# Multiplying zeros in the last turns of an edge stage on one core

### What is the reference?

```python
q, k, v = (h @ Wq), (h @ Wk), (h @ Wv)            # 8 heads of 32
scores = einsum('ehd,ehd->eh', q[edge_dst], k[edge_src]) / sqrt(32)
m = segment_max(scores, edge_dst)
ex = exp(scores - m[edge_dst])
denom = segment_sum(ex, edge_dst)
agg = segment_sum(ex[:, :, None] * v[edge_src], edge_dst)
attn_out = agg / (denom[:, :, None] + 1e-9)
```

### Which lines change?

In turns 51, 52 and 53 TensorE gets products of zeros into the idle PSUM tile PQ. One of them stands ahead of each scatter step that has no expand step beside it (so it is behind the mark of the step before), and twelve of them ahead of the first scatter step of a group, in front of that step's wait for VectorE's rescaling. Since they write to PQ, TensorE also waits once, ahead of slot 2, for VectorE's third (turn 51) or last (turns 52 and 53) reading of it.

```diff
+            def keep_busy(n):
+
+                for _ in range(n):
+                    nc.tensor.matmul(PQ[:, 0, 0:AW], ZERO[:, 0:P], ZERO[:, 0:AW], start=True, stop=True)
+
-            def slot(grow, sums, at, to, extra, then_grow=None, then_sums=None):
+            def slot(grow, sums, at, to, extra, then_grow=None, then_sums=None, fill=0):
...
                     if sums:
+                        keep_busy(fill * (12 if sums[2] == 0 and j == 0 else 1))
                         scatter(*sums, j, to[j])
...
-                at, to = slot(grow[0], sums[0], at, to, extra[0], grow[1], sums[1])
-                at, to = slot(grow[1], sums[1], at, to, extra[1], grow[2], sums[2])
-                at, to = slot(grow[2], sums[2], at, to, extra[2], grow[3], sums[3])
-                slot(grow[3], sums[3], at, to, extra[3])
+                ending = isinstance(i, int) and i >= TURNS - 1
+                quiet = int(ending and not k_part)
+                at, to = slot(grow[0], sums[0], at, to, extra[0], grow[1], sums[1], quiet)
+                at, to = slot(grow[1], sums[1], at, to, extra[1], grow[2], sums[2], quiet)
+                if ending:
+                    pe.wait_ge(mulled, 4 * TURNS - (1 if k_part else 0))
+                at, to = slot(grow[2], sums[2], at, to, extra[2], grow[3], sums[3], int(ending))
+                slot(grow[3], sums[3], at, to, extra[3], fill=int(ending))
```

### Where does the old version spend its time?

The page is one execution under the profiler, slowest core; times in us unless marked ns, Lnnn a source line. Parts: engine busy times, 40 slices in busy tenths (PEclk is TensorE's granted clock), DMA queues, the critical chain, the costliest instruction groups (busy, mean ns, idle before and its releaser), DMA issues. The chain is left out here.

```text
span 1934.7 us, 34445 instructions
## 1 busy us (share of the span) xinstructions
PE 1695.6 (88%) x6805; PEld 1059.8 (55%) x6806; DVE 1372.5 (71%) x2644; ACT 1083.7 (56%) x2754; POOL 1007.8 (52%) x1104
## 2 busy tenths in 40 slices
PE   5899996789999999998999999899998799819997
PEld 2444443555555555555555555555555378706665
DVE  4746443788888888888888888888888379971111
ACT  2444433466666666666666666666666379912221
POOL 3111113777666667776767776676664044404332
PEclk9999998899999999999999999999999689959999
DMA  6554556888888888888888888888885069722110
GB/s 202 189 181 154 199 175 202 246 248 239 234 229 229 240 233 228 229 234 231 230 238 235 231 230 230 232 232 238 232 226 157 2 172 248 220 75 68 48 54 31
DMA packets 215240, 374.88 MB, mean 194 GB/s; under 512 B 33729, under 2 KB 139434, under 8 KB 215130
## 3 DMA queue, kind: packets, MB, share of 16 engines
q0 software_dynamic: 70592, 232.25, 42.0%
q1 hardware_dynamic: 140358, 138.20, 23.7%
q10 hardware_dynamic: 4212, 3.56, 0.7%
HBM read 311.06 MB, written 63.65 MB: 194 GB/s over the span
## 5 line engine op out<-in xcount | busy, mean ns | idle before, releaser
L838 POOL DMA_INDIRECT arena<-kv_rows,source x832 | 813.2, 977 | 357.4 <-issue 224.3
L982 PE MATMUL PACC<-arena 128*128 (+1 forms) x1664 | 590.7, 437 | 11.0 <-DVE PACC L1181 3.8
L968 PE MATMUL PQ<-block_rows,arena 128*128 x1664 | 515.2, 400 | 61.9 <-DVE arena L1107 58.2
L889 ACT ACTIVATE block_rows<-PACC x832 | 319.3, 384 | 366.7 <-PE PACC L988 299.1
L968 PEld LDWEIGHTS PQ<-block_rows,arena 128*128 128x128 f32 x1664 | 300.7, 193 | 121.6 <-issue 79.3
L982 PEld LDWEIGHTS PACC<-arena 128*128 128x128 f32 x1664 | 257.0, 192 | 55.8 <-issue 44.9
L1107 DVE TENSOR_TENSOR arena<-PQ,arena 128x1024 f32<-128x1024 f32 x208 | 253.9, 1221 | 37.0 <-DMA arena<-kv_rows,source 22.5
L1121 DVE TENSOR_TENSOR arena<-arena,PSM 128x1056 f32<-128x1056 f32 x208 | 259.2, 1247 | 27.1 <-PE PSM L1040 27.1
L464 PE MATMUL PP<-w_project,arena 128*128 128x512 f32 x588 | 267.3, 605 | 0.0
L1113 DVE TENSOR_REDUCE w_project<-arena 128x32 f32<-128x1024 f32 x208 | 251.9, 1212 | 0.0
L988 PEld LDWEIGHTS PACC<-arena 1*128 1x128 bf16 x832 | 75.5, 91 | 291.2 <-issue 291.2
(11 more groups left out here) (263 smaller groups left out, 2006.1 us busy)
## 6 DMA issues: line engine op xcount, KB each, us to landing
arena<-rel_rows SPq DMA_DIRECT2D x104, 256.0 KB
arena<-kv_rows,source POOLq DMA_INDIRECT x832, 3.8
kv_rows<-arena SPq DMA_DIRECT2D x49, 260.0 KB, 2.0
w_project<-chunk_tables SPq DMA_DIRECT2D x52, 132.0 KB
xn_rows<-arena SPq DMA_DIRECT2D x49, 128.5 KB, 4.1
xn_rows<-arena SPq DMA_DIRECT2D x49, 128.0 KB, 1.8
mix_v_rows<-arena SPq DMA_DIRECT2D x49, 128.0 KB, 2.0
mix_k_rows<-arena SPq DMA_DIRECT2D x49, 128.0 KB, 1.9
```

Of the source, the lines that this page charges most:

```text
L838: nc.gpsimd.indirect_dma_start(out=RING[:, u * GROUP + j, :], out_offset=None, in_=m.kv_d[:, :], in_offset=bass.IndirectOffsetOnAxis(ap=m. ...
L889: nc.scalar.activation(m.QA[:, ds(w // 4, AW)], PA[:, ds(bank(w % 4), AW)], ACT.Copy).then_inc(shut, 1)
L968: ins = nc.tensor.matmul(PQ[:, q % 2, j * D:(j + 1) * D], OHT[:, q // 2, 4 * (q % 2) + j, :], m.QA[:, ds(start, D)], start=True, stop=True)
L982: nc.tensor.matmul(PA[:, ds(bank(v % 4), AW)], OH[:, q // 2, 4 * (q % 2) + j, :], m.arena[:, ds(place + (4 * q + j) * KVW + D, AW)], start ...
```

### What were the times without the change?

| | us |
|---|---|
| median of three runs | 1936.66 |
| lowest and highest of them | 1935.44, 1942.25 |
| the profiled execution, its own time | 1936.41 |
| its span, first to last instruction | 1934.7 |
| TensorE busy in the span | 1695.6 (88%) |
| VectorE busy | 1372.5 (71%) |
| ScalarE busy | 1083.7 (56%) |
| GpSimd busy | 1007.8 (52%) |

### What did the forecast say?

The prediction took TensorE at 1.2 GHz, half speed for 30.7 us near the edge phase's end, as the bound. Gains of 11.5 less 1.1 and 0.2 made 10.2 us, from 1936.41 to 1926.2 us; range 1922.5 to 1934.5.

### Faster or slower?

The edit saved 0.58% of the run time.

| | before | after |
|---|---|---|
| median of 14 runs each, us | 1941.19 | 1926.97 |
| lowest and highest | 1923.95, 1944.79 | 1923.5, 1928.94 |
| profiled execution, its span | 1936.41, 1934.7 | 1925.22, 1923.5 |

The changed kernel takes 0.9942 of the time before, with a 95% interval from 0.9922 to 0.9961. It is faster by 0.6%, some 11 us between the means; the medians lie 14 us apart. The second thing that the table shows is as large: 14 runs of before spread over 21 us, those of after over 5.4. The experiments say why.

A forecast was written before the change was run, and what follows sets the result against it.

The forecast's parts named there:

- The clock term: Turns 51 and 52: 20 scatter steps at full speed give 10.9 us, small products 0.55; together 11.5 us saved.
- the first rival: Behind 1497.95 the clock falls despite the zeros, which cost 3.7 us: 1940.1 us, or 1945 if it lasts; chance 0.10.
- What came before the fall: Turn 51: after a 1.73 us wait the clock stayed; after a 1.69 us wait among lone steps it fell.
- A single zero: One product ahead of a lone scatter step: about 0.04 us each, 1.1 us for the 27 on the path.
- The twelve: Zeros ahead of a group's first scatter step: hidden beneath VectorE's work in turn 51, 0.2 us of delay in turn 52.
- The added wait: TensorE's wait ahead of slot 2 for VectorE's reading of PQ: already met where it stands, costing nothing.
- What is late next: Ahead of turn 52's rescaling at full speed: TensorE still later than VectorE, by about half a microsecond.
- The wait for the scores: Turn 52, after the first quad of group 50: TensorE waits from near 1501.1 until 1502.29, 1.2 us without zeros.
- the later fall: Rival: the clock falls after TensorE's 1.2 us wait in turn 52, for some 5 to 10 steps: 1929 to 1932; chance 0.09.
- The end of the phase: From the last mark to the next phase's first operation: moves with the mark, 11.4 us behind it, covering any slow clock.
- the fourth rival: The time behind the last mark does not move with it and eats up to all the gain: 1931 to 1936; chance 0.07.
- The 4.9 us: Part of the 6.35 us wait before the next phase that the profile does not show; assumed to move with the last mark.

The follow-up runs named there:

- the third trace: The kernel before, unedited, traced once more: 1941.9 us, with 44.43 us from group 49's mark to the last mark.
- warm starts: The changed kernel plus products in TensorE's waits at the openings of the output and feed-forward phases: median 1922.28 us, ratio to before 0.9913.

### Why was the prediction right?

- **The clock term, 11.5 us.** Right in kind and size. The stretch behind the wait ran at 1.00 to the last mark, and the tail fell by 10.62 us, against the 10.2 forecast; with the measured costs of the zeros added back (27 x 0.02 and 0.2) the clock gave some 11.4. That the zeros would count was only argued ahead of the run; the one-row kernel shows how narrow it was: with one row in place of 128 the first rival's side comes true, at 1954.
- **What came before the fall.** The prediction set two waits side by side: ahead of turn 51, with expand steps behind it, "the clock stayed", and among lone steps it fell. That is so in its trace. In six of the thirteen traces the clock fell behind the first wait too and was back after 3.4 us, so the two places differ in how long the half clock lasts more than in whether it comes.
- **A single zero, 0.04 us.** Measured 0.02: 0.768 a step against 0.745. The reason given for it, a hidden weight load, is in the rows of 0.61 and 0.71 us and in the weight loads shown above. The Trainium skill's rule against it ("TensorE: Matmul & The Clock Gate", Part 3, on weight loads overlapping only with products on other rows of the array) does not hold for this pair: both use all 128 rows. Behind the product of one row, in the one-row kernel, the load was not hidden.
- **The twelve, 0.2 us of delay.** In turn 52 mark to step took 1.46 us against 1.16, and the step is then 0.1 shorter: 0.2. In turn 51, 1.78 us lie between mark and step, 0.08 less than before, so the zeros are beneath VectorE's work as forecast.
- **The added wait** was to cost nothing. The first zeros of slot 2 follow the small products with no idle time between (1491.99, 1492.14).
- **What is late next.** VectorE was to have half a microsecond of cover ahead of the second rescaling; it had 0.71.
- **The wait for the scores**, 1.2 us forecast, is 1.22, and the later fall that was feared behind it did not come.
- **The end of the phase** moved with the mark: 11.43 us from the last mark to the next phase's first operation, and 11.4 in every trace of the study, so the fourth rival is out. TensorE's last products ran at half clock, 2.04 us in place of 1.13, and the barrier hid it, as forecast. The 4.9 us that the prediction could not name are in the trace of every run, though in no view of the profile: a DRAIN instruction on GpSimd, 9.37 us long each time, begins 1.0 us behind the last mark, behind L848, and ends 1.1 us ahead of the next phase's first operation.
- **What the forecast had too small** is the change against the median. It took 1936.41 as typical for before, which by the later traces is one tail of several. The 14 runs had a median of 1941.19, like the third trace, where the clock did not come back ahead of the last mark. So the distance between the medians is 14 us where 10.2 were forecast, while the changed kernel's own time was missed by 0.8 us. That closeness is in part luck, since its 14 runs spread over 5.4 us. The step that was missing: a state that ends by itself after 30.7 us in one trace can end earlier or later in another, and three runs from 1935 to 1942 had already hinted at it.

Open: what decides when the clock comes back among lone steps, what differs by up to 3 us in the output phase from run to run, and where the warm starts gain their time.

### What carries over to other kernels?

Read the granted clock at the places where a pipeline runs dry. Here a wait of 1.7 us among lone steps was followed by 13.7 to 41 us of the tail at half TensorE's speed, differently in each execution, so a wide spread of times is a hint. Zeros in such a wait were nearly free, since they write to an idle tile and end before the wait does. Start with the one wait that precedes the fall and the steps around it, here 19 products out of 58. Give them the array's full height, and place single ones where they hide a weight load; a second one in the same place pays for its columns in full.

### What did the runs show of the hardware?

A busy TensorE in the profile is not enough for its clock. With products of one row it was busy 10.00 us of 10 and stayed at 0.50 to the end of the phase; with the same number of columns and 128 rows of zeros it stayed at 1.00. That the values were zeros did not keep the products from holding the clock (other values were not run). The Trainium skill, in "TensorE: Matmul & The Clock Gate", Part 1, reports zeros as harmless to another limiter, the one of peak current, and has this gate follow how busy the engine is; the runs agree that zeros count, and add that in this kernel the rows matter.
